# Attention context formed transposed, in two column halves, from probabilities divided before the product

### What does this kernel compute?

```python
q = split_heads(x @ wq + bq)
k = split_heads(x @ wk + bk)
v = split_heads(x @ wv + bv)
scores = jnp.einsum('bhqd,bhkd->bhqk', q, k) * scaling + attn_bias[:, None]
attn = jax.nn.softmax(scores, axis=-1)
ctx = jnp.einsum('bhij,bhjd->bhid', attn, v)
attn_out = ctx.transpose(0, 2, 1, 3).reshape(b, n, d) @ wo + bo
x = _rmsnorm(x + attn_out, alpha1, gamma1)
ff = jax.nn.silu(x @ w1 + b1) @ w2 + b2
x = _rmsnorm(x + ff, alpha2, gamma2)
# around it: _layernorm(x_in + x)
```

### What does the change do?

The exponentials also accumulate their row sums, by ScalarE. VectorE divides the probabilities, half of the heads at a time, before TensorE transposes them. The context is formed transposed: v is the weight operand, in windows of 64 columns, and the transposed probabilities of 128 columns are moved; v has gaps of zeros between heads, so that a window that reaches over a head's end adds zero. The output is written to PSUM partitions 0 to 63 or 64 to 127 by turns. Transposing the context falls away. Orders of work and bank assignments of all engines are new, five more dummy matmuls stand in the first projection, GpSimd clears v at the start, and some small tensors are placed elsewhere.

```diff
-        v = sb("v", [P, TILES, HEADS, DH + 1])
+        v = sb("v", [P, TILES, HALF, V_PAIR])
...
+        CONTEXT_PARTS = ((0, 0, True, False), (1, 1, True, False), (0, 1, False, True), (1, 2, False, True), (2, 2, True, False), (2, 3, False, True))
+
+        def v_window(t, head, at):
+            start = head % 2 * V_ODD + at
+            pair = head // 2
+            whole = v[:, t, :, :].rearrange("p c n -> p (c n)")
+            return whole[:, pair * V_PAIR + start : pair * V_PAIR + start + 64]
...
+            def keep_busy(times):
+                for _ in range(times):
+                    nc.tensor.matmul(psum[:, BANKS - 1, 0:P], probs[:, 0, :], probs[:, 0, :], start=True, stop=True)
...
                             if k == 0 and m == 0 and n == QK // 2:
+                                keep_busy(5)
                                 pe.wait_ge(hi_done["qk", 0].sem, 2)
...
             def transpose_probs(g, t):
-                pe.wait_ge(exp_done.sem, exp_done.at(g, t + 1))
...
                 for half in range(2):
+                    pe.wait_ge(probs_done.sem, probs_done.at(g, 2 * t + half + 1))
...
-                for h in range(HEADS):
-                    c, odd = divmod(h, 2)
-                    done = nc.tensor.matmul(
-                        bank("context", g, t)[:, h * (DH + 1) : (h + 1) * (DH + 1)],
-                        probsT[:, odd * HALF + c, :], v[:, t, h, :], start=True, stop=True,
-                    )
+                for first in (0, HALF):
+                    for block, head, start, stop in CONTEXT_PARTS:
+                        c, part = divmod(first // HALF * 3 + block, 2)
+                        done = nc.tensor.matmul(
+                            bank("context", g, t)[64 * part : 64 * (part + 1), tokens(c)],
+                            v_window(t, first + head, 64 * block - DH * head),
+                            probsT[:, (head % 2) * HALF + (first + head) // 2, :], start=start, stop=stop,
+                        )
                 done.then_inc(ctx_done.sem, 1)
-
-            def transpose_context(g, t):
-                pe.wait_ge(context_done.sem, context_done.at(g, t + 1))
-                free_bank("ctxT", g, t)
-                for c in range(KD):
-                    done = nc.tensor.transpose(bank("ctxT", g, t)[:, tokens(c)], context[:, tokens(c)], ident[:, :])
-                done.then_inc(ctxT_done.sem, 1)
...
-                    done = nc.scalar.activation(probs[:, j, :], probs[:, j, :], ACT.Exp, bias=neg_max[:, j : j + 1])
-                if quarter == 3:
+                    done = nc.scalar.activation(
+                        probs[:, j, :], probs[:, j, :], ACT.Exp, bias=neg_max[:, j : j + 1], accum_out=exp_sum[:, j : j + 1])
+                if quarter % 2 == 1:
                     done.then_inc(exp_done.sem, 1)
...
-            def normalize_context(g, t):
...
+            def normalize_probs(g, n):
+                heads = slice(n % 2 * HALF, (n % 2 + 1) * HALF)
+                dve.wait_ge(exp_done.sem, exp_done.at(g, n + 1))
+                nc.vector.reciprocal(inv_sum[:, heads], exp_sum[:, heads]).then_inc(inv_sum_done.sem, 1)
+                dve.wait_ge(inv_sum_done.sem, inv_sum_done.at(g, n + 1))
                 nc.vector.tensor_tensor(
+                    probs[:, heads, :], probs[:, heads, :], inv_sum[:, heads].unsqueeze(2).to_broadcast([P, HALF, P]), ALU.mult,
+                ).then_inc(probs_done.sem, 1)
```

More of the change, by code:

```diff
@@ L33 @@
 SYNC_ORDER = """
-    ident.0:0 adj.0:0 xT.1:0 rows.0:0 heads.0:0-2 wo.0:1 xT.2:0 wo.0:0 w1.0:2 wo.0:2 x1.0:0 heads.1:0 w1.0:0 adj.1:0
-    heads.1:1-2 w2.0:1 w2.0:0 w2.0:2 rows.0:1 xT.3:0 heads.2:0-2 w1.0:1 adj.2:0 adj.3:0 x1.1:0 x_gamma2.0:0
-    heads.3:0-2 x_gamma2.1:0 x1.2:0 out.0:0-1 x1.3:0 out.1:0-1 x_gamma2.2:0 x_gamma2.3:0 out.2:0-1 out.3:0-1
+    adj.0:0 wo.0:1 xT.1:0 wo.0:2 ident.0:0 heads.0:0-2 rows.0:0 xT.2:0 wo.0:0 w1.0:2 x1.0:0 heads.1:0-2 w2.0:1 adj.1:0
+    w1.0:1 xT.3:0 w1.0:0 w2.0:0 w2.0:2 rows.0:1 heads.2:0-2 adj.2:0 x1.1:0 heads.3:0-2 adj.3:0 x_gamma2.0:0
@@ L37 @@
+    x_gamma2.1:0 x1.2:0 out.0:0-1 x1.3:0 out.1:0 x_gamma2.2:0 out.1:1 x_gamma2.3:0 out.2:0-1 out.3:0-1
 """
 TENSOR_ORDER = """
[L39 to L51, removed]
+    v.0:0-1@0,1 qk.1:0-1@2,3 scores.0:0-1@4,5,6,7 qk.1:2-5@2,3,4,5 v.1:0@0 probsT.0:0@2,3 qk.2:0-2@4,5,1 context.0:0@6
@@ new lines @@
+    qk.2:3@2 scores.1:0@7,3 probsT.0:1@4,5 v.1:1@1 context.0:1@2 attention_out.0:0@6 qk.2:4-5@4,7 v.2:0@5
+    probsT.1:0@3,0 scores.1:1@1,2 v.2:1@6 attention_out.0:1@3 context.1:0@4 qk.3:0-2@1,0,3 x1T.0:0-1@7,1 qk.3:3-4@0,3
+    up.0:0-1@7,0 attention_out.1:0@1 up.0:2-3@2,3 probsT.1:1@4,7 up.0:4-5@0,2 scores.2:0-1@3,7,4,0 context.1:1@2
+    up.0:6@3 qk.3:5@7 attention_out.1:1@2 up.0:7-8@3,5 probsT.2:0@7,1 up.0:9-11@2,6,3 down.0:0@4 down.0:1-3 v.3:0@5
+    down.0:4 x1T.1:0-1@0,2 scores.3:0@6,1 context.2:0@7 up.1:0-1@0,3 probsT.2:1@2,7 down.0:5 down.0:6@6 down.0:7-11
@@ new lines @@
+    up.1:2-5@1,4,7,0 context.2:1@2 scores.3:1@3,6 attention_out.2:0@1 probsT.3:0@4,7 up.1:6-7@0,2 attention_out.2:1@4
+    up.1:8@3 down.1:0@1 up.1:9-11@0,2,3 down.1:1-3 x1T.2:0-1@6,4 v.3:1@0 down.1:4 up.2:0-2@2,6,3 down.1:5 down.1:6@4
+    down.1:7-11 probsT.3:1@5,0 context.3:0@2 up.2:3-7@7,6,1,3,4 attention_out.3:0@5 context.3:1@2 up.2:8-9@7,6
+    attention_out.3:1@0 up.2:10@1 down.2:0@3 down.2:1 up.2:11@4 x1T.3:0@2 down.2:2 x1T.3:1@5 down.2:3-4 up.3:0-1@0,7
+    down.2:5 down.2:6@6 down.2:7-11 up.3:2-11@1,2,4,5,3,0,7,1,2,6 down.3:0@4 down.3:1-5 down.3:6@5 down.3:7-11
@@ L52 @@
 """
 SCALAR_ORDER = """
[L54 to L58, removed]
@@ L59 @@
-    exp.3:4-5 squares2.0:0-1 exp.3:6-7 probsT.3:0 silu.1:2 ctxT_hi.2:1 silu.1:3-10 probsT.3:1 silu.1:11 squares1.2:0-1
-    ctxT_hi.3:0 x1T_hi.2:0-1 squares2.1:0-1 silu.2:0-9 ctxT_hi.3:1 silu.2:10-11 squares1.3:0-1 squares2.2:0
-    x1T_hi.3:0-1 squares2.2:1 silu.3:0-11 squares2.3:0-1
+    qk.0:0-5 w_hi.0:1 qk.1:0 w_hi.0:2 qk.1:1 exp.0:0-2 qk.1:2-3 exp.0:3 qk.1:4-5 w_hi.0:5 probsT.0:0 exp.0:4-7
+    qk.2:0-2 ctxT_hi.0:0 qk.2:3 probsT.0:1 exp.1:0-3 ctxT_hi.0:1 w_hi.0:4 w_hi.0:3 squares1.0:0 probsT.1:0 qk.2:4
@@ new lines @@
+    w_hi.0:6 w_hi.0:8 exp.1:4 squares1.0:1 qk.2:5 qk.3:0 ctxT_hi.1:0 exp.1:5 qk.3:1-2 x1T_hi.0:0-1 qk.3:3-4 silu.0:0
+    exp.1:6-7 silu.0:1-3 probsT.1:1 silu.0:4-5 ctxT_hi.1:1 exp.2:0-1 silu.0:6 exp.2:2-3 qk.3:5 squares1.1:0-1
+    silu.0:7-10 exp.2:4-7 x1T_hi.1:0 probsT.2:0 x1T_hi.1:1 silu.0:11 ctxT_hi.2:0 squares2.0:0 exp.3:0 silu.1:0
+    probsT.2:1 exp.3:1-2 silu.1:1 squares2.0:1 exp.3:3 silu.1:2-5 ctxT_hi.2:1 probsT.3:0 squares1.2:0 silu.1:6-7
+    exp.3:4 silu.1:8 squares1.2:1 silu.1:9-10 x1T_hi.2:0-1 silu.1:11 silu.2:0-1 exp.3:5-7 squares2.1:0 silu.2:2
@@ L62 @@
+    squares2.1:1 ctxT_hi.3:0 probsT.3:1 silu.2:3-7 ctxT_hi.3:1 squares1.3:0-1 silu.2:8-10 x1T_hi.3:0-1 silu.2:11
+    squares2.2:0 silu.3:0-3 squares2.2:1 silu.3:4-11 squares2.3:0-1
 """
 VECTOR_ORDER = """
-    xT_split.1:0 add_adj.0:0-1 max.0:0-1 xT_split.2:0 w_hi.0:0 v.0:0-1 probsT.0:0 add_adj.0:2-3 max.0:2-3 w_lo.0:2
-    context.0:0 w_lo.0:5 probsT.0:1 ctxT_lo.0:0 context.0:1 add_adj.1:0-1 max.1:0 ctxT_lo.0:1 max.1:1 w_lo.0:3
-    residual1.0:0 w_hi.0:7 residual1.0:1 add_adj.1:2 probsT.1:0 v.1:0-1 max.1:2 add_adj.1:3 w_lo.0:8 max.1:3
@@ L67 @@
[L67 to L81, removed]
@@ L82 @@
-    hidden_hi.3:5 z.2:1 hidden.3:7 hidden_hi.3:6-7 hidden.3:8 hidden_hi.3:8 hidden_lo.3:8 hidden.3:9 out.2:0
-    hidden.3:10 hidden_hi.3:9 hidden.3:11 hidden_hi.3:10-11 hidden_lo.3:9-10 y2.3:0 out.2:1 z.3:0 y2.3:1 z.3:1
-    out.3:0-1
+    xT_split.1:0 add_adj.0:0-1 max.0:0-1 v.0:0 xT_split.2:0 w_hi.0:0 norm.0:0 w_lo.0:2 norm.0:1 v.0:1 add_adj.0:2-3
+    max.0:2 probsT.0:0 max.0:3 w_lo.0:5 norm.0:2-3 w_hi.0:7 ctxT_lo.0:0 add_adj.1:0 probsT.0:1 max.1:0 add_adj.1:1
+    max.1:1 v.1:0 norm.1:0 residual1.0:0 v.1:1 norm.1:1 ctxT_lo.0:1 w_lo.0:4 w_lo.0:3 add_adj.1:2 probsT.1:0 max.1:2
@@ new lines @@
+    xT_split.3:0 residual1.0:1 w_lo.0:6 x1_scaled.0:0-1 x1.0:0-1 w_lo.0:8 x1T_lo.0:0-1 add_adj.1:3 ctxT_lo.1:0
+    norm.1:2 max.1:3 hidden.0:0 norm.1:3 hidden_hi.0:0 hidden.0:1 hidden_hi.0:1 probsT.1:1 hidden.0:2 hidden_hi.0:2
+    hidden.0:3 hidden_hi.0:3 add_adj.2:0 hidden.0:4 add_adj.2:1 max.2:0 hidden.0:5 hidden_hi.0:4-5 ctxT_lo.1:1
+    residual1.1:0 max.2:1 norm.2:0 v.2:0 residual1.1:1 norm.2:1 v.2:1 hidden.0:6 add_adj.2:2-3 hidden.0:7
+    hidden_hi.0:6-7 x1_scaled.1:0-1 hidden.0:8-10 max.2:2 hidden_hi.0:8-10 hidden_lo.0:8 max.2:3 hidden_lo.0:9-10
@@ new lines @@
+    x1.1:0-1 probsT.2:0 norm.2:2 x1T_lo.1:0-1 norm.2:3 ctxT_lo.2:0 hidden.0:11 hidden_hi.0:11 add_adj.3:0-1 y2.0:0
+    max.3:0-1 probsT.2:1 z.0:0 norm.3:0 hidden.1:0-1 hidden_hi.1:0-1 y2.0:1 out.0:0 z.0:1 hidden.1:2 hidden_hi.1:2
+    hidden.1:3-4 norm.3:1 hidden_hi.1:3 hidden.1:5 ctxT_lo.2:1 add_adj.3:2 max.3:2 residual1.2:0 hidden_hi.1:4-5
+    residual1.2:1 hidden.1:6-7 add_adj.3:3 hidden_hi.1:6-7 x1_scaled.2:0-1 x1.2:0-1 hidden.1:8 hidden_hi.1:8
```

(116 more changed lines are left out.)

### What did one profiled run look like?

The page is one execution under the profiler, slowest core; times in us unless marked ns, Lnnn a source line. Parts: engine busy times, 40 slices in busy tenths (PEclk is TensorE's granted clock), DMA queues, the critical chain, the costliest instruction groups (busy, mean ns, idle before and its releaser), DMA issues.

```text
span 208.0 us, 3925 instructions; the slowest of 8 cores (205.3 to 208.0 us)
## 1 busy us (share of the span) xinstructions
PE 196.8 (95%) x1462; PEld 193.3 (93%) x1462; DVE 142.7 (69%) x295; ACT 103.8 (50%) x255; POOL 73.7 (35%) x91
## 2 busy tenths in 40 slices
PE   6699899999999999999999999999999999999960
PEld 6699899999999999999999999999999999999950
DVE  1372389588989687775339874896875956779353
ACT  3244279567767479374404655602674423864110
POOL 0000033007000528260101777242776540565921
PEclk9999999999999999999999999999999999999996
DMA  5971396697500240000000221010024000011011
GB/s 108 256 213 55 73 366 206 159 301 295 168 25 0 75 142 0 0 3 0 0 5 2 78 75 43 0 38 3 4 72 154 0 0 0 5 60 55 3 38 76
DMA packets 9076, 16.40 MB, mean 79 GB/s; under 512 B 1248, under 2 KB 6880, under 8 KB 9056
## 3 DMA queue, kind: packets, MB, share of 16 engines
q1 hardware_dynamic: 9056, 16.14, 25.3%
HBM read 13.77 MB, written 1.57 MB: 74 GB/s over the span
## 4 chain that ended last, share of the span: by engine, by line
PE 93%; DMA 3%; DVE 1%; ACT 1%; POOL 0%; SPq 0%; issue 0%; POOLq 0%; ACTq 0%
PE psum L456 71%; PE psum L571 7%; PE psum L500 4%; PE psum L547 4%; PE psum L557 4%; DMA stage<-watt_in 3%; PE psum L601 1%; PE psum L581 1%; DVE y L922 0%; POOLq L131 0%; DVE bn L926 0%; DVE y L911 0%; POOL rstd L1006 0%; ACT w_hi L738 0%; ACT psum L731 0%
## 5 line engine op out<-in xcount | busy, mean ns | idle before, releaser
L456 PE MATMUL psum<-x1T_hi,w_hi 128*128 128x256 f32 x162 | 46.5, 287 | 0.0
L456 PE MATMUL psum<-x1T_hi,w_lo 128*128 128x256 f32 x162 | 45.7, 282 | 0.0
L456 PE MATMUL psum<-x1T_lo,w_hi 128*128 128x256 f32 x162 | 45.6, 281 | 0.0
L999 POOL TENSOR_TENSOR hT_lo<-hT,hT_hi 128x256 fp32r<-128x256 f32 x36 | 28.7, 807 | 27.0 <-DVE hT_hi L896 27.0
L888 DVE SCALAR_TENSOR_TENSOR hT<-hT,half_z 128x256 f32<-128x256 f32 x48 | 24.8, 519 | 15.1 <-ACT hT L727 14.7
L723 ACT ACTIVATE half_z<-psum,cols_scaled 128x256 f32<-128x256 f32 x48 | 22.7, 473 | 21.1 <-PE psum L456 12.6
L456 PE MATMUL psum<-w_hi,hT_hi 128*128 128x384 f32 x96 | 33.2, 346 | 0.0
L456 PE MATMUL psum<-w_lo,hT_hi 128*128 128x384 f32 x96 | 32.5, 338 | 0.0
L456 PE MATMUL psum<-w_hi,hT_lo 128*128 128x384 f32 x96 | 32.5, 338 | 0.0
L456 PEld LDWEIGHTS psum<-x1T_hi,w_hi 128*128 128x128 f32 x162 | 30.5, 188 | 0.2
L456 PEld LDWEIGHTS psum<-x1T_lo,w_hi 128*128 128x128 f32 x162 | 30.7, 189 | 0.0
(11 more groups left out here) (97 smaller groups left out, 402.5 us busy)
## 6 DMA issues: line engine op xcount, KB each, us to landing
stage<-w_in SPq DMA_DIRECT2D x6, 768.0 KB, 6.8
stage<-watt_in SPq DMA_DIRECT2D x8, 192.0 KB, 6.0
x<-x_in SPq DMA_DIRECT2D x4, 384.0 KB, 3.8
x_gamma<-x_in SPq DMA_DIRECT2D x4, 384.0 KB, 3.3
out<-y SPq DMA_DIRECT2D x8, 192.0 KB, 1.9
xT<-xT_in SPq DMA_DIRECT2D x3, 384.0 KB, 5.3
rows<-rows_in SPq DMA_DIRECT2D x1, 960.0 KB, 14.0
stage<-watt_in SPq DMA_DIRECT2D x2, 384.0 KB, 7.5
```

The costliest lines, as they stand in the source:

```text
L456: done = nc.tensor.matmul(out, left[a](step), right[b](step), start=first and n == 0 and m == 0, stop=last and n == len(steps) - 1 and m == 2,
L999: nc.gpsimd.tensor_tensor(hT_lo[:, f, :], hT[:, f % RING, :], plain(hT_hi[:, f, :]), ALU.subtract).then_inc(hT_lo_by_pool.sem, 1)
```

### What were the times without the change?

| what | before |
|---|---|
| time, median of 3 runs | 210.52 us (210.22 to 211.17) |
| profiled execution, its own time / span of its slowest core | 209.82 us / 208.0 us |
| TensorE busy | 196.8 us (95%) |
| VectorE / ScalarE / GpSimd busy | 142.7 (69%) / 103.8 (50%) / 73.7 us (35%) |
| chain that ended last, TensorE's share | 93% |
| chain, shares of context (L571) / its transposes (L581) / scores (L547) | 6.6% / 1.3% / 4.2% |
| VectorE busy between 40 and 60 us | 18.05 us of 20 |
| granted TensorE clock from 0 to 200 us | 1.00 |

### What was predicted before the run?

TensorE was taken to bound the kernel after the first 23 us. From 210.5 us, less 5 for TensorE's work, less 1 at the start, plus 1 of new waits: about 205.5 us, 8 times in 10 between 202 and 210.

### What happened to the run time?

Change in run time: -3.1%.

| what | before | changed |
|---|---|---|
| time, median of 4 runs each | 210.73 us (210.22 to 211.17) | 203.97 us (203.63 to 204.32) |
| ratio, 95% interval | | 0.9686 (0.9661 to 0.9710) |
| the same kernels timed once more on another chip | 209.73 us | 204.55 us, ratio 0.9786 (0.9714 to 0.9859) |
| profiled execution / span of its slowest core | 209.82 / 208.0 us | 203.63 / 201.8 us |
| TensorE busy | 196.8 us | 191.3 us |

The change is faster by 3.1% on the first occasion and by 2.1% on the second. In some executions of the experiments, of either form of the kernel, one die's clock was low and the time above 220 us; the medians given here leave them out.

The account below looks back on a forecast made before the run.

Parts of the forecast that it names:

- Column halves overlap as row halves do: Context step on TensorE: 24 records at 68 ns, about 1.6 us, 0.1 us less a step, 0.8 us over 8 tiles.
- The removed transposes are worth 4.0 us: TensorE's context: the change removes its transposes, 4.0 us in all, part of about 5 us that TensorE loses.
- The start is worth 1 us: Kernel start: five more dummy matmuls let the first v start 1 to 2 us sooner; counted as 1 us.
- they fill the wait so that the full pace comes earlier: Start: dummies fill 1.73 us between warm-up and first projections; six matmuls then taking 1.48 us may reach 0.84 us sooner.
- the splits of the weights then bind the first v: Kernel start: with the first v 1 to 2 us sooner, the weights' splits become what limits it.
- New waits of 1 us from the longer softmax: Softmax chain: some 14 us of added ScalarE and VectorE work lengthens it; 1 us of new waits allowed.
- The other side: Context step: column halves do not overlap, 2.6 us a step, TensorE gains 3 us net, about 213.5 us; slower 0.11.

### Why was the prediction right, and where its sizes were off?

**The main cause.** The time fell from 210.73 to 203.97 us because TensorE, which is busy almost without a gap, has less to do between its first v matmul and its last: 179.0 us instead of 184.7 us (medians of eight cores). Of these 5.7 us the transposes of the context give 2.2 us, the context itself 2.1 us, unchanged matmuls that run a little closer together 1.5 us and the scores 0.5 us; other transposes take 0.6 us back. What makes the new form pay is that context matmuls into alternate column halves overlap: with the same matmuls sorted by half, a tile's context took 2.38 us instead of 1.51 us and the kernel 210.32 us, no faster than before. The rest comes from the start, where the latest core began v at 14.68 us instead of 16.63 us.

**Column halves overlap as row halves do: right.** The scores step alternates between row halves and takes 68 ns for each record (an fp32 matmul leaves two in the trace); the prediction took this over for 24 records of a tile's context, 1.6 us a step, 0.8 us less in all. The step took 1.51 us, 63 ns a record, against 1.73 us before, which is 8 x 0.22 = 1.8 us by the chain and 2.1 us by the starts of the matmuls. The term was less than half of what came.

**The removed transposes are worth 4.0 us: too large.** This was the busy time of their group, and it is a union of modelled spans that overlap with the next matmul. From start to next start they took 2.16 us, and putting three per tile back made TensorE's work 2.6 us longer. The busy column was the wrong one to sum; the chain's share of the transposes, 1.3% of 208 us or 2.7 us, stood in the table of the profile before.

**A part that was not forecast.** 1.5 us more came from the streams of 256- and 384-column matmuls (72.55 to 71.75 and 77.02 to 76.28 us), with unchanged work. The streams are broken by fewer steps of other kinds, 20 instead of 27, but this hardly explains it: above the pace of the others, the first matmuls behind a break take 1.9 us in all instead of 2.3 us, and the last ones ahead of a break 0.8 us instead of 0.5 us. Most of the gain lies inside the streams: from one start to the next, the 256-column matmuls on x1 took 117.6 ns instead of 119.8 ns (471 of them), the 384-column ones on the hidden values of the FFN 173.9 ns instead of 176.6 ns, while those on x rose from 115.6 to 119.6 ns (101 of them). The pace was the same with the column halves kept apart and with the transposes put back (117.7 ns on x1). The orders of work, the bank assignments and the places of the tensors changed together and no run separates them, so the cause stays open. The scores were not forecast either: two pairs of their steps now stand directly behind each other, 1.99 us for 32 records where one step of 16 takes 1.09 us.

**The start is worth 1 us: right in size.** The five dummies alone took the kernel before from 209.13 to 208.00 us. The reason given, that they fill the wait so that the full pace comes earlier, held on the slow cores: without them in the changed kernel six matmuls of 256 columns take 1.48 us, with them 0.88 us. The wait lies inside the first projection, behind its first three matmuls, and not ahead of it as the prediction read. That the splits of the weights then bind the first v did not come: only two cores of the changed kernel wait for them there, 0.2 us, three wait 0.5 to 0.7 us for ScalarE to take q and k out of PSUM, and the slowest core starts v without a wait, after one of 0.71 us for x.

**New waits of 1 us from the longer softmax: too large.** VectorE has 13.9 us of new work for 6.1 us that it dropped, and only one wait of 0.6 us on the slowest core hangs on it, and none on five of the eight cores. Without the multiplications that divide the probabilities the kernel took 203.73 us against 204.55 us, within the intervals, and TensorE's body 178.58 us against 178.88 us. Work on engines that TensorE does not wait for cost next to nothing; that the order leaves TensorE other matmuls meanwhile is the likely reason, and no run shows it.

**The other side.** The way to a slower kernel, halves that do not overlap, was the right one to name: in the run with the halves apart a step took 2.38 us (2.6 us was forecast) and the kernel 210.32 us (213.5 us was forecast; the steps alone make 8 x 0.22 = 1.8 us of the difference).

The sum, 5 + 1 - 1 = 5 us to 205.5 us, came out 1.5 us above the 203.97 us of the first occasion and 1 us above the 204.55 us of the second: the transposes were oversized by some 2 us, context and streams undersized by some 3 us, and the waits oversized by under 1 us. That TensorE's loss of 5 us came near the measured 5.7 us is in part luck, since these errors cancel.

### What carries over to other kernels?

Where an engine never waits, sum its work by the distance from one start to the next, not by busy time of overlapping spans. A matmul with 64 output partitions is worth alternating with one for the other 64: the order inside the step decided between 1.51 and 2.38 us, and with it the whole gain. A second engine may take on some 14 us of new work for it (2.8 us net here, as it dropped other work), as long as its results are not what the first one waits for.
